# First batch of a two-layer graph kernel: scores from fp32 queries and keys on four row groups, with the preparation of masks and constants placed among them

### What is the reference?

```python
# x: (8, 1024, 128) fp32, adj: (1024, 1024) int32; every weight is 128 x 128
def layer0(x, adj, Wq, bq, Wk, bk, Wv, bv, Wo, bo, gamma, beta):   # 4 heads of 32
    q, k, v = ((x @ W.T + b).reshape(B, N, 4, 32).transpose(0, 2, 1, 3) for W, b in ...)
    scores = clip(q @ k.T / sqrt(32), -10, 10)
    scores = where(adj == 0, -10, scores)
    ctx = softmax(scores) @ v                       # heads joined to 128 columns
    return layernorm(ctx @ Wo.T + bo + x) * gamma + beta

def layer1(h, adj, W, a):
    Wh = h @ W
    e = leaky_relu(Wh @ a[:128] + (Wh @ a[128:]).T, 0.2)
    return elu(softmax(where(adj > 0, e, -inf)) @ Wh)

x = layernorm(x + layer0(x, ...))
x = layernorm(x + layer1(x, ...))
```

### What was edited?

In batch 0 the bias is added to whole fp32 queries and keys, which stay where they are (`q_all`, `k_all`); head h is on partitions 32h to 32h + 31 of both. Four fp32 matmuls over 32 partitions each, on four row groups of TensorE, write the four heads of one half of the queries into four PSUM banks, two heads to each buffer; the stacking transfers of this batch are gone, and so are its low parts on VectorE. A slot then holds two heads of one half of the queries, and clip, sums and products index it so. Both buffers have to be free before the four matmuls go. The preparation is ordered anew: Wq and Wk are loaded ahead of x, all eight compares of the adjacency matrix stand ahead of the bias tiles, and the first two exponentials and the first set of scores stand between the mask blocks. The constants of the second layer are formed in `ps_u` among the turns. Batches 1 to 7 keep their computation; their semaphore counts are lowered by one batch.

```diff
@@ -93,6 +93,8 @@
         xT = sb("xT", [P, N])
         k_st = sb("k_st", [P, HEADS, N], F32R)
         q_st = sb("q_st", [P, HEADS, N], F32R)
+        q_all = sb("q_all", [P, N])
+        k_all = sb("k_all", [P, N])
         v_sb = sb("v_sb", [P, NT, F])
         e_sb = sb("e_sb", [P, E_SLOTS, N])
         p_sb = sb("p_sb", [P, P_SLOTS, N])
@@ -121,9 +123,9 @@
         k_lo = u_sb[:, 3, :].bitcast(F32R)
         adj_i = [(u_sb if t < 4 else p_sb)[:, 4 + t % 4, :].bitcast(I32) for t in range(NT)]
-        adj_bf = [p_sb[:, n, 0:N // 2].bitcast(BF16) for n in range(2)]
-        w_nat = [xT[:, n * F:(n + 1) * F] for n in range(4)] + [w1_nat[:]]
-        w1_t = e_sb[:, 0, 0:F]
+        adj_bf = [p_sb[:, n // 2, n % 2 * HALF:(n % 2 + 1) * HALF].bitcast(BF16) for n in range(NT)]
+        w_nat = [acc[:, n * F:(n + 1) * F] for n in range(4)] + [w1_nat[:]]
+        w1_t = acc[:, 4 * F:5 * F]
         z0T = u_sb[:, 4, :]
         wh = u_sb[:, 5, :]
@@ -252,9 +254,11 @@
         @block.sync
         def _(sp):
+            for n, w in enumerate((Wq, Wk)):
+                sp.dma_start(w_nat[n], w).then_inc(w_loaded[n], 16)
             sp.dma_start(x_sb[:], x[0].rearrange("(t p) f -> p t f", p=P)).then_inc(x_loaded, 16)
-            for n, w in enumerate((Wq, Wk, Wv, Wo, W1)):
-                sp.dma_start(w_nat[n], w).then_inc(w_loaded, 16)
+            for n, w in enumerate((Wv, Wo, W1), 2):
+                sp.dma_start(w_nat[n], w).then_inc(w_loaded[n], 16)
             sp.dma_start(a_sb[:, 0:1], a1[0:P, :]).then_inc(b_loaded, 16)
             sp.dma_start(a_sb[:, 1:2], a1[P:2 * P, :]).then_inc(out_stored, 16)
@@ -268,12 +272,12 @@
                                  src[h * DH:(h + 1) * DH, :].bitcast(F32)).then_inc(done, 16)
                 for src, quads, done in ((q_hi, (0, 2), hi_ready), (q_lo, (1, 3), lo_ready)):
-                    sp.wait_ge(done, i * 2 + 1)
+                    sp.wait_ge(done, (i if done is hi_ready else i - 1) * 2 + 1)
                     for quad in quads:
                         for h in range(HEADS):
                             copies(q_st, src, quad, h, q_stacked)
                 sp.wait_ge(hi_ready, i * 2 + 2)
-                sp.wait_ge(lo_ready, i * 2 + 2)
+                sp.wait_ge(lo_ready, i * 2)
                 for h in range(HEADS):
                     for quad in range(4):
                         copies(k_st, k_hi if quad < 2 else k_lo, quad, h, k_stacked[h])
@@ -290,7 +294,6 @@
                 sp.dma_start(out[i, s, :].rearrange("(t p) f -> p t f", p=P),
                              out_sb[:, s].rearrange("p (t f) -> p t f", f=F)).then_inc(out_stored, 16)
-            stack(0)
             load_x(1)
             for i in range(B):
                 if i < B - 1:
@@ -380,14 +382,29 @@
                 act.wait_ge(done, i + 1)
                 act.activation(hi, src[:], ACT.Identity, bias=bias_col[:, n:n + 1]).then_inc(hi_ready, 1)
+            def whole_part(n):
+                src, dst, done = ((ps_u, q_all, q_ps), (ps[0], k_all, k_ps))[n]
+                act.wait_ge(done, 1)
+                act.activation(dst[:], src[:], ACT.Identity, bias=bias_col[:, n:n + 1]).then_inc(hi_ready, 1)
             def save_v(i, src):
                 act.wait_ge(v_ps, i + 1)
                 act.activation(v_sb[:].rearrange("p t f -> p (t f)"), src[:], ACT.Copy
                                ).then_inc(v_ready, 1)
+            def exponential(i, g, tail):
+                act.wait_ge(scores_ready, i * NT * HEADS + g + 1)
+                if g >= SLOTS:
+                    act.wait_ge(u_ready, i * NT * NH + ((g - SLOTS) // HEADS + 1) * NH)
+                elif tail and g in (E_SLOTS, E_SLOTS + 1):
+                    act.wait_ge(h_ps, i * NT - int(g == E_SLOTS))
+                act.activation(slot(g), ps[g % 2][:], ACT.Exp, scale=SCALE
+                               ).then_inc(exp_ready, 1)
             def first_layer(i, tail):
                 def log_sums(j, which=slice(0, N), half=NH - 1):
                     act.wait_ge(sums_ready, i * NT * NH + j * NH + half + 1)
@@ -400,16 +417,8 @@
                     act.activation(r_slot(j)[:, which], r_slot(j)[:, which], ACT.Exp, scale=-1.0
                                    ).then_inc(r_ready, 1)
-                for g in range(NT * HEADS):
-                    act.wait_ge(scores_ready, i * NT * HEADS + g + 1)
-                    if g >= SLOTS:
-                        act.wait_ge(u_ready, i * NT * NH + ((g - SLOTS) // HEADS + 1) * NH)
-                    elif tail and g in (E_SLOTS, E_SLOTS + 1):
-                        act.wait_ge(h_ps, i * NT - int(g == E_SLOTS))
-                    act.activation(slot(g), ps[g % 2][:], ACT.Exp, scale=SCALE
-                                   ).then_inc(exp_ready, 1)
+                for g in range(0 if i else EARLY, NT * HEADS):
+                    exponential(i, g, tail)
                     if tail and g in TAIL_ACT:
                         second_end(i - 1, *TAIL_ACT[g])
                     if g in LOG_AT:
@@ -490,17 +499,31 @@
             save_xT(0)
+            act.wait_ge(wT_ps, 2)
+            act.activation(w_t[:, 2:4, :].rearrange("p a f -> p (a f)"), ps[1][:, 0:2 * F], ACT.Copy
+                           ).then_inc(wT_ready, 1)
+            act.activation(w1_t, ps[1][:, 2 * F:3 * F], ACT.Copy).then_inc(wT_ready, 1)
             act.wait_ge(consts, 4)
             act.wait_ge(b_loaded, 7 * 16)
-            high_part(0, 0)
-            high_part(0, 1)
-            save_v(0, ps[1])
-            for t in range(NT):
+            whole_part(0)
+            whole_part(1)
+            def clip_block(t):
                 q = slice(t * P, (t + 1) * P)
                 act.wait_ge(adj_ps, t + 1)
                 act.activation(clip_t[:, :, q], adj_t(t).rearrange("p (c q) -> p c q", q=P),
                                ACT.Identity, bias=lo_col[:], scale=HI).then_inc(clip_made, 1)
+            clip_block(0)
+            clip_block(1)
+            save_v(0, ps[1])
+            clip_block(2)
+            clip_block(3)
+            exponential(0, 0, False)
+            clip_block(4)
+            exponential(0, 1, False)
+            for t in range(5, NT):
+                clip_block(t)
             act.wait_ge(adj_cmp, 2 * NT)
             first_layer(0, False)
             for i in range(B - 1):
@@ -541,37 +568,46 @@
                                    start=True, stop=True)
                 mm.then_inc(v_ps, 1)
-            def scores(i, j, h, tail):
+            def scores(i, j, h):
                 g = j * HEADS + h
                 if g == 0:
-                    if tail:
-                        pe.wait_ge(pT_act, i * NT - 1)
-                        pe.wait_ge(pT_dve, i * NT - 1)
-                    else:
-                        pe.wait_ge(lo_ready, i * 2 + 2)
-                    pe.wait_ge(q_stacked, i * 4 * HEADS * 16 + 4 * HEADS * 16)
+                    pe.wait_ge(pT_act, i * NT - 1)
+                    pe.wait_ge(pT_dve, i * NT - 1)
+                    pe.wait_ge(q_stacked, i * 4 * HEADS * 16)
                 elif g == 1:
-                    if tail:
-                        pe.wait_ge(pT_act, i * NT)
-                        pe.wait_ge(pT_dve, i * NT)
-                    else:
-                        pe.wait_ge(v_ready, 1)
+                    pe.wait_ge(pT_act, i * NT)
+                    pe.wait_ge(pT_dve, i * NT)
                 else:
                     pe.wait_ge(exp_ready, i * NT * HEADS + g - 1)
                 if j == 0:
-                    pe.wait_ge(k_stacked[h], i * 4 * 16 + 4 * 16)
+                    pe.wait_ge(k_stacked[h], i * 4 * 16)
                 for half in range(NH):
                     s = slice(half * HALF, (half + 1) * HALF)
                     mm = pe.matmul(ps[g % 2][:, s], k_st[:, h, j * P:(j + 1) * P], q_st[:, h, s],
                                    start=True, stop=True)
                 mm.then_inc(scores_ready, 1)
+            def direct_scores(j, half):
+                g = j * HEADS + 2 * half
+                if g == 0:
+                    pe.wait_ge(hi_ready, 2)
+                    pe.wait_ge(v_ready, 1)
+                else:
+                    pe.wait_ge(exp_ready, g)
+                for h in range(HEADS):
+                    d = slice(h * DH, (h + 1) * DH)
+                    mm = pe.matmul(ps[h // 2][:, h % 2 * HALF:(h % 2 + 1) * HALF],
+                                   k_all[d, j * P:(j + 1) * P], q_all[d, half * HALF:(half + 1) * HALF],
+                                   start=True, stop=True)
+                    if h % 2:
+                        mm.then_inc(scores_ready, 1)
             def first_layer(i, tail):
-                def probs(j, h):
-                    return slot(j * HEADS + h)
+                def probs(j, h, half):
+                    if i == 0:
+                        return slot(j * HEADS + 2 * half + h // 2)[:, h % 2 * HALF:(h % 2 + 1) * HALF]
```

(110 more changed lines are left out.)

### What does the profiler show before the change?

How to read it: one execution, slowest core, us unless ns; L and a number is a source line. 1 busy time by engine, 2 the same in 40 slices (tenths; PEclk the granted TensorE clock), 3 DMA queues, 4 the chain that set the end, 5 groups by cost and what they waited for, 6 DMA issues and landing times.

```text
span 823.8 us, 13610 instructions
## 1 busy us (share of the span) xinstructions
PE 718.3 (87%) x4941; PEld 431.9 (52%) x4941; DVE 724.3 (88%) x1501; ACT 648.7 (79%) x891; POOL 64.0 (8%) x84
## 2 busy tenths in 40 slices
PE   4479979899899998899898998999888998989785
PEld 3323478335763368434783357633684337833475
DVE  1569988998989989999989989899889998899886
ACT  2469778897788969887888968889698877889574
POOL 0001001010010101010010100101010100101000
PEclk9769989999899999999999998999999998999888
DMA  7953376142851537433762527515464437605100
GB/s 259 205 123 71 59 166 142 46 95 57 188 141 39 103 82 175 90 71 72 154 151 55 103 61 170 141 41 102 102 157 88 81 61 166 141 27 99 30 0 26
DMA packets 42513, 85.29 MB, mean 104 GB/s; under 512 B 6608, under 2 KB 24016, under 8 KB 42448
## 3 DMA queue, kind: packets, MB, share of 16 engines
q1 hardware_dynamic: 31216, 46.48, 23.8%
q0 software_dynamic: 10368, 37.75, 22.4%
q10 hardware_dynamic: 864, 0.20, 0.2%
HBM read 8.92 MB, written 4.19 MB: 16 GB/s over the span
## 4 chain that ended last, share of the span: by engine, by line
PE 40%; DVE 28%; ACT 17%; issue 8%; DMA 4%; SPq 3%; DVEq 0%; ACTq 0%; POOLq 0%
PE ps_rest L599 7%; PE ps_u L587 7%; PE ps L567 7%; DVE p_sb L764 6%; DVE e_sb L764 6%; ACT p_sb L462 5%; PE ps_u L682 5%; PE ps L670 5%; ACT p_sb L456 4%; DVE u_sb L756 3%; SPq L267 3%; DMA acc<-u_sb 2%; DVE p_sb L880 2%; DVE u_sb L826 2%; PE ps L622 2%
## 5 line engine op out<-in xcount | busy, mean ns | idle before, releaser
L764 DVE SCALAR_TENSOR_TENSOR p_sb<-p_sb,clip_t 128x1024 f32<-128x1024 f32 x184 | 215.4, 1215 | 3.6 <-ACT p_sb L411 3.6
L411 ACT ACTIVATE p_sb<-ps 128x1024 f32<-128x1024 f32 x184 | 178.7, 1027 | 11.0 <-PE ps L567 11.0
L567 PE MATMUL ps<-q_st,k_st 128*128 128x512 f32 x512 | 164.6, 434 | 24.4 <-DMA k_st<-u_sb 11.4
L567 PEld LDWEIGHTS ps<-q_st,k_st 128*128 128x128 f32 x512 | 85.4, 192 | 133.0 <-ACT p_sb L411 79.1
L587 PE MATMUL ps_u<-p_sb,v_sb 128*32 128x512 f32 x736 | 122.4, 597 | 13.0 <-DVE acc L756 8.2
L682 PE MATMUL ps_u<-u_sb,p_sb 128*128 128x128 f32 x1024 | 128.6, 280 | 0.0
L682 PEld LDWEIGHTS ps_u<-u_sb,p_sb 128*128 128x128 f32 x1024 | 124.4, 197 | 1.3
L599 PE MATMUL ps_rest<-p_sb,ones 128*32 128x512 f32 x736 | 122.7, 598 | 0.0
L670 PE MATMUL ps<-ident,p_sb 128*128 128x128 f32 x512 | 72.9, 288 | 31.5 <-ACT p_sb L462 30.8
L764 DVE SCALAR_TENSOR_TENSOR e_sb<-e_sb,clip_t 128x1024 f32<-128x1024 f32 x72 | 85.7, 1216 | 12.3 <-ACT e_sb L411 12.3
L456 ACT ACTIVATE p_sb<-p_sb,sd_col 128x1024 f32<-128x1024 f32 x64 | 73.2, 1143 | 23.2 <-DVE row_max L880 23.2
(11 more groups left out here) (108 smaller groups left out, 829.0 us busy)
## 6 DMA issues: line engine op xcount, KB each, us to landing
acc<-u_sb POOLq DMA_DIRECT2D x40, 512.0 KB, 4.5
q_st<-u_sb SPq DMA_DIRECT2D x128, 128.0 KB, 2.4
k_st<-u_sb SPq DMA_DIRECT2D x128, 128.0 KB, 2.4
xb_sb<-rows POOLq DMA_DIRECT2D x16, 512.0 KB, 5.0
xb_sb<-x_sb POOLq DMA_DIRECT2D x16, 512.0 KB, 6.5
x_sb<-in_x SPq DMA_DIRECT2D x8, 512.0 KB, 4.3
out_dram<-u_sb SPq DMA_DIRECT2D x16, 256.0 KB, 2.3
u_sb<-in_adj SPq DMA_DIRECT2D x4, 512.0 KB, 8.7
```

The source lines that it names most:

```text
L411: act.activation(slot(g), ps[g % 2][:], ACT.Exp, scale=SCALE).then_inc(exp_ready, 1)
L567: mm = pe.matmul(ps[g % 2][:, s], k_st[:, h, j * P:(j + 1) * P], q_st[:, h, s], start=True, stop=True)
L764: dve.scalar_tensor_tensor(out=slot(g), in0=slot(g), scalar=LO, in1=clip_t[:, j, :], op0=ALU.max, op1=ALU.min).then_inc(probs_ready, 1)
```

### How fast was the old version?

| | before |
|---|---|
| median of 3 runs | 827.78 us (826.4 to 828.09) |
| profiled execution, its own time | 825.64 us |
| its span | 823.8 us |
| mean granted TensorE clock | 0.953 |
| busy: TensorE / VectorE / ScalarE | 718.3 / 724.3 / 648.7 us |
| TensorE busy, 0 to 60 us by tens | 0, 8.77, 5.09, 3.43, 4.45, 9.80 us |
| granted clock, 0 to 60 us by tens | 1.00, 1.00, 0.99, 0.50, 0.50, 0.81 |

### Faster or slower?

Run time went down by 1.4%.

| | before | after |
|---|---|---|
| median | 827.93 us (826.4 to 829.18, 4 runs) | 816.07 us (813.89 to 818.83, 4 runs) |
| ratio | | 0.9856, 95% interval 0.9813 to 0.9899 |
| profiled execution, its own time / span | 825.64 / 823.8 us | 817.8 / 815.9 us |
| attention loop of batch 0 left at | 93.91 us | 82.59 us |
| from there to the same point of batch 7 | 672.8 us | 676.0 us |

What follows compares the result with a forecast made beforehand. Preparation was to end near 31 us and VectorE to end batch 0 near 78 us. A start 16.5 us earlier less 2.5 us of steps gave 14 us, less 1.5 us for the clock 12.5 us: 815.3 us, range 810.5 to 822.

Steps and rivals of the forecast that it cites:

- main mechanism: Batch 0: dropping the stacked-key transfers starts its loop 16.5 us earlier, for a gain of 12.5 us.
- four terms of the sum: Batch 0: start 16.5 us earlier, longer steps costing 2.5 us, low clock 1.5 us, nothing for the last step.
- one step failed: Batch 0: VectorE has 46.4 us of clips and scalings left from about 31 us, so ends near 78 us.
- the preparation comes last: Start of batch 0: without transfers, ScalarE mask blocks and VectorE bias tiles end last, both at about 31 us.
- Row groups overlap: Batch 0 scores: eight fp32 records on row groups take about 1.1 us if they overlap like column groups.
- The strongest rival: Batch 0 scores: eight records run one by one in 3.8 us, step 5.7 us, about 852 us; slower had chance 0.09.
- The step: Batch 0 loop: scores wait for both exponentials, about 3.15 us instead of 2.98, costing 2.5 us over 15 steps.
- The clock: Start of batch 0: a low matmul clock takes 1.5 us off the gain.
- The start: Batch 0 attention loop: it starts 16.5 us earlier than before.
- the price of that ring: Batch 0 loop: matmuls waiting for both exponentials cost 2.5 us over 15 steps.
- Reaching the end whole: Batches 1 to 7: all keep their work, so the 12.5 us gain reaches the kernel's end whole.

Runs made afterwards that it cites:

- direct scores alone: Changed kernel's fp32 row-group scores kept, with the preparation in the order of the kernel before; 827.67 us, ratio to before 1.0025.
- new order alone: Kernel before, with stacked F32R scores and their 32 transfers, given the changed kernel's preparation order; 828.85 us, ratio 1.0036.
- TensorE kept busy: Changed kernel plus six unread fp32 matmuls, four after the second set of scores and two after the third; 815.79 us, ratio 0.9894.
- waits split: Changed kernel with matmuls of heads 0 and 1, and of 2 and 3, each waiting only for their buffer's exponential; 816.77 us.

### Why was the prediction right, and where its terms were off?

Predicted were 815.3 us (810.5 to 822), a gain of 12.5 us; measured were 816.07 us, a gain of 11.9 us. The main mechanism held; four terms of the sum were off and partly made up for each other, and one step failed.

**The main cause.** The change ends the wait of batch 0 for its stacked queries and keys, and it also moves the preparation out of the place that this wait had hidden. The first scores come at 20.40 instead of 34.63 us, and the regular loop is reached 13.8 us earlier (the fifth set of scores at 41.69 us, the fifth pair before at 55.51). About 2.5 us of that go back through a longer step, so that the batch leaves its attention loop at 82.59 instead of 93.91 us: 11.3 us. Both kernels cut to batch 0 show 10.2 us (152.2 against 142.02).

**The transfers were not the whole wait.** The prediction said that the preparation comes last once the transfers are gone, and put its end at 31 us; the third exponential ran at 29.93 us, released by the bias tiles. That both parts are needed was shown: with direct scores and the old order batch 0 was 2.6 us shorter, with the new order and stacked scores 1.1 us, together they give 11.3. In the old order ScalarE makes all mask blocks until 29.9 us and TensorE the constants until 32.2 us before the first scores, and four sets of scores then run at half clock (2.09 us each); the third set starts at 40.59 us instead of 31.92. With the stack kept, 32 transfers run beside the loads of the adjacency matrix, those of the queries take 8.7 us each instead of 2.8, and the first score comes at 38.55 us. Neither kernel was faster than the kernel before in its median (827.67 and 828.85 us).

**Row groups overlap.** Four fp32 matmuls over 32 partitions each leave eight records. The prediction put them at 1.1 us, because sixteen records on four column groups take 1.92 us; they take 1.14 us. The strongest rival, that the eight run one after another in 3.8 us and the kernel takes about 852 us, did not come.

**The step.** 3.15 us from one set of scores to the next were forecast for waiting on both exponentials, and 3.17 us measured. With the wait split, so that each two matmuls wait only for the exponential that frees their buffer, the step fell to 3.04 us, which shows the reason. The last step was not in the sum: an inverse of the sums stands between its two exponentials, and the last set starts 4.11 us after the one before it, 0.9 us more.

**The clock was undersized.** The prediction took off 1.5 us for a low clock. The granted clock was 0.50 from about 32 to 42 us, after TensorE had run 0.17 us in four; sets of scores took 2.09 us and the first sums 3.57. With extra matmuls in that gap the sets took 1.14 us, and 2.6 us of batch 0 went away, as the last set started at 73.33 instead of 77.51 us with 1.57 us of earlier preparation taken off.

**The start was undersized too.** The prediction's loop starts 16.5 us earlier than before, and nothing in it says how this follows from a preparation that ends at 31 us. Worked back from the traces, with 2.6 us taken off for the clock and in steps of 3.17 us, the first set would stand at 26.4 us, and before, in steps of 2.98 us back from 89.23, at 44.5: 18.1 us. With 2.9 us for fifteen steps (2.5 were forecast), 0.9 for the last one (nothing) and 2.6 for the clock (1.5), 11.7 us are left, which is 89.23 less 77.51; the last set takes 1.14 us where the last score took 0.73, and that makes 11.3. So the forecast of 12.5 us came near partly by luck: the start was 1.6 us too small and the three costs together 2.4 us too small.

**A step that failed.** VectorE was given as what ends the batch, near 78 us, by 46.4 us of clips and scalings from 31 us on. Its last clip ended at 82.10 us, with a wait of about 0.6 us in most steps: it was never full. The ring of scores and exponentials between TensorE and ScalarE set the pace, and the end came out near only because the price of that ring was also in the sum.

**Reaching the end whole** was asserted of the gain, and this stays partly open. In the profiled executions batches 1 to 7 took 672.8 us before and 676.0 us after, with unchanged work, so 11.3 us became 7.9 of span; the medians say 11.9, with an interval of 8.4 to 15.5 us (1.01% to 1.87% of 827.93). Batch 0 scatters too: cut to it, the kernel before took 151.4 us in two executions and 153.0 in two, so that the 10.2 us between the medians are 11.0 between the profiled executions. What part of the difference between these and 11.9 us is more than scatter was not settled.

### What carries over to other kernels?

When a transfer is the last thing that a first iteration waits for, look up what ends next before counting its removal: here each half of the change took 1 to 3 us off the first batch in one execution and nothing off the median, and both together took 11. A set of small-contraction fp32 matmuls on separate row groups, each to its own bank, costs little more than column groups do for as many records (1.14 us for eight, against 1.92 for sixteen), but if it needs all buffers free at once, it gives back the overlap that two buffers had bought. Read a gain of 1% in one stage from the time at which that stage ends, and time the stage alone, when the rest of the kernel scatters by as much.

### What did the runs show of the hardware?

The instructions of one later batch took 95.3 to 97.9 us in the six profiled kernels that compute all batches, less where the granted clock of the batch was higher. Three batches of the changed kernel, one execution (columns as above):

```profile
82.59:179.65 97.06, 87.68 (x612) 52.22 (x606) 89.30 (x185) 79.74 (x111) 7.82 (x9) 0.96 0.47 102
275.04:372.62 97.58, 89.61 (x612) 54.49 (x608) 89.21 (x185) 79.78 (x111) 7.86 (x9) 0.95 0.48 103
469.67:564.95 95.28, 87.06 (x613) 51.82 (x609) 89.13 (x185) 79.66 (x111) 7.88 (x9) 0.98 0.49 106
```

VectorE and ScalarE are as busy in all three; only the clock (0.96, 0.95, 0.98) and TensorE's busy time differ, and with them the batch by 2.3 us. Over seven batches this came to 672.8, 676.0, 674.0, 674.4, 678.1 and 675.3 us in those six (before, after, direct scores alone, new order alone, TensorE kept busy, waits split). Executions of the kernel before show the same trend, though not in each pair: 820.78 us at a mean clock of 0.957, 828.85 at 0.945 and 832.69 at 0.937, but 831.14 at 0.949. That the clock is the cause of these differences was not tested. Why the clock falls in one batch and less in the next was not tried.
